# The transfers of the row maxima into q's blocks, issued by ScalarE in place of SyncE

### Which function is being tuned?

```python
h = tokens(x)                                    # 16x16 patches @ conv_w + bias, positions, class tokens
z = layernorm(h)
q, k, v = heads(z @ Wq.T + bq), heads(z @ Wk.T + bk), heads(z @ Wv.T + bv)   # 12 heads of 16
q, k = apply_rope(q), apply_rope(k)
scores = einsum('bhqd,bhkd->bhqk', q, k) / sqrt(16)
attn = softmax(where(causal, -inf, scores))
h = h + (attn @ v) @ Wo.T + bo
h = h + ffn(layernorm(h))    # patches: one MLP of 768; six class rows: two gated experts each
```

### What does the change do?

`send_m_rows` moves from SyncE's list to ScalarE's. It stays in slot 8. In ScalarE's list it stands behind the exponential of that slot, which belongs to the image before, and ahead of the rounding of rope's result, the copy of v and the other copies of the slot. Its wait for `s_m_rows`, the transfers and the semaphore that they raise stay as they are.

```diff
--- before.py
+++ after.py
-            def send_m_rows(image):
-                m, (pair, a) = image_no(image), image
-                sp.wait_ge(s_m_rows, m + 1)
-                to = qk[buffer_of(pair)]
-                for e in range(2):
-                    row = 64 * e + 3 * HD
-                    sp.dma_start(to[row:row + 2, 0, :, a * T:(a + 1) * T].bitcast(F32),
-                                 m_rows[e * H:(e + 1) * H, :].bitcast(F32)).then_inc(s_m[a], 16)
...
             def steps(pair):
                 for s in range(SLOTS):
-                    for i, _ in images_due(M_SEND_AT, pair, s):
-                        send_m_rows(i)
                     for q, part in pairs_due(BLOCKS_AT, pair, s):
                         qk_blocks(q, part)
...
+            def send_m_rows(image):        # ScalarE's
+                m, (pair, a) = image_no(image), image
+                act.wait_ge(s_m_rows, m + 1)
+                to = qk[buffer_of(pair)]
+                for e in range(2):
+                    row = 64 * e + 3 * HD
+                    act.dma_start(to[row:row + 2, 0, :, a * T:(a + 1) * T].bitcast(F32),
+                                 m_rows[e * H:(e + 1) * H, :].bitcast(F32)).then_inc(s_m[a], 16)
...
                 for s in range(SLOTS):
                     for i, p in images_due(SOFTMAX_AT, pair, s):
                         exps(i, p)
+                    for i, _ in images_due(M_SEND_AT, pair, s):
+                        send_m_rows(i)
                     for q, t in pairs_due(ROPE_HIGH_AT, pair, s):
                         rope_high(q, t)
```

### What does the profiler show before the change?

How to read it: one execution, slowest core, us unless ns; L and a number is a source line. 1 busy time by engine, 2 the same in 40 slices (tenths; PEclk the granted TensorE clock), 3 DMA queues, 4 the chain that set the end, 5 groups by cost and what they waited for, 6 DMA issues and landing times. The chain is left out here.

```text
span 1607.5 us, 44639 instructions
## 1 busy us (share of the span) xinstructions
PE 1474.3 (92%) x13094; PEld 1236.7 (77%) x13094; DVE 1167.5 (73%) x6064; ACT 658.9 (41%) x1465; POOL 831.0 (52%) x1950
## 2 busy tenths in 40 slices
PE   5789998999999999899999999999789999999978
PEld 4667777777777777777777777787589999999967
DVE  3578777886767878688677688876368888888851
ACT  1234454454444544454444454454333333333321
POOL 4345564554545556455455455553255666656530
PEclk9889999998999999999899999999989999999989
DMA  5567545665446654566554567444161111111100
GB/s 183 113 118 131 109 97 107 132 140 102 96 98 115 139 112 114 97 129 128 101 122 97 96 132 125 95 71 65 52 179 48 57 44 57 45 49 54 47 28 8
DMA packets 79139, 153.98 MB, mean 96 GB/s; under 512 B 12850, under 2 KB 53465, under 8 KB 78553
## 3 DMA queue, kind: packets, MB, share of 16 engines
q1 hardware_dynamic: 78906, 151.17, 43.9%
HBM read 59.47 MB, written 19.46 MB: 49 GB/s over the span
## 5 line engine op out<-in xcount | busy, mean ns | idle before, releaser
L659 ACT ACTIVATE probsT<-ps_t 128x536 f32<-128x536 f32 x384 | 235.2, 613 | 388.6 <-PE ps_t L550 388.6
L469 PE MATMUL ps_c<-conv_w,x 128*128 128x192 f32 (+1 forms) x1536 | 329.0, 347 | 20.4 <-POOL v L389 13.4
L774 DVE CUSTOM_DVE_ANT_0 junk<-ps_s,mask 128x128 f32<-128x128 f32 x768 | 218.7, 285 | 152.3 <-issue 150.0
L776 DVE CUSTOM_DVE_ANT_0 junk<-ps_s,mask 70x198 f32<-70x198 f32 x768 | 272.5, 355 | 0.2 <-issue 0.2
L1037 POOL TENSOR_TENSOR hidden_lo<-hidden,hidden_hi 128x384 fp32r<-128x384 f32 x192 | 199.4, 1058 | 132.9 <-DVE hidden_hi L1175 132.9
L469 PEld LDWEIGHTS ps_c<-conv_w,x 128*128 128x128 f32 (+1 forms) x1536 | 231.6, 174 | 45.9 <-issue 24.0
L439 POOL TENSOR_SCALAR_AFFINE_SELECT probsT<-probsT 128x256 f32<-128x256 f32 (+1 forms) x768 | 251.7, 347 | 0.0
L435 POOL TENSOR_TENSOR pool_carrier<-eps 1x1 f32<-1x1 f32 x384 | 71.0, 185 | 338.0 <-ACT probsT L659 337.7
L1123 ACT ACTIVATE hidden<-f_ps,b 128x384 f32<-128x384 f32 x192 | 111.8, 582 | 235.7 <-PE f_ps L1072 208.6
L1089 PE MATMUL f_ps<-w_parts,hidden_hi 128*128 128x384 f32 x576 | 182.2, 366 | 15.2 <-DVE result L1189 14.7
L534 PEld LDWEIGHTS ps_s<-qk 48*128 48x128 f32 (+1 forms) x1536 | 98.3, 164 | 116.2 <-issue 84.3
(11 more groups left out here) (154 smaller groups left out, 2961.1 us busy)
## 6 DMA issues: line engine op xcount, KB each, us to landing
x<-in_x SPq DMA_DIRECT2D x64, 594.0 KB, 5.8
qk<-qk_high SPq DMA_DIRECT2D x256, 148.5 KB, 5.6
qk<-qk_low SPq DMA_DIRECT2D x128, 148.5 KB, 7.6
hres<-h SPq DMA_DIRECT2D x32, 384.0 KB, 5.8
f_h<-h_patch SPq DMA_DIRECT2D x32, 288.0 KB, 2.9
out<-result SPq DMA_DIRECT2D x64, 96.0 KB, 1.7
h_patch<-hres SPq DMA_DIRECT2D x64, 91.5 KB
a<-in_a SPq DMA_DIRECT2D x2, 2880.0 KB
```

The lines of the kernel that those rows point to most:

```text
L469: mm = pe.matmul(ps_c[0:rows, t * D:(t + 1) * D], x[:, a, c, at:at + rows], conv_w[:, c, :], start=(c == 0), stop=(c == KC - 1))
L659: act.activation(probsT[:, p_slot(image, p), :, :], ps_t[:, :, 0:T + T1], ACT.Exp, scale=SCALE)\
L774: dve.tensor_tensor_reduce(junk[0:T0, e, 0:T0], ps_s[e][0:T0, 0:T0], mask0[:, :], -1.0, 1e38, ALU.add, ALU.min, negmax[0:T0, a, 0, e, p:p ...
L776: dve.tensor_tensor_reduce(junk[0:T1, e, T0:T0 + T], ps_s[e][0:T1, T0:T0 + T], mask1[:, :], -1.0, 1e38, ALU.add, ALU.min, negmax[0:T1, a, ...
```

### How fast was the old version?

| what | value |
|---|---|
| median of 3 runs | 1613.26 us (1605.61 to 1616.95) |
| the profiled execution, its own time | 1609.26 us |
| its span in the trace | 1607.5 us |
| mean granted clock of TensorE | 0.959 of full speed |
| TensorE, matmul, busy | 1474.3 us (92%) |
| VectorE busy | 1167.5 us (73%) |
| GpSimd busy | 831.0 us (52%) |
| ScalarE busy | 658.9 us (41%) |

### What happened to the run time?

New time over old: 1.015, so slower.

The changed kernel takes 1630.78 us (median of 4 runs, 1624.55 to 1637.35) against 1609.43 us before (median of 4, 1603.55 to 1616.95): a ratio of 1.015, 95% interval 1.0106 to 1.0193. The profiled execution of the changed kernel took 1625.03 us, 15.8 us more than that of before; each trace is of one execution.

What follows compares the result with a forecast made beforehand. The prediction took TensorE to set the pace. Delays of 0.76 to 1.35 us over 64 images gave 49 to 86 us at most; with half the lower figure absorbed, 1613 + 25 = 1638 us, range 1592 to 1678 us.

Steps and rivals of the forecast that it cites:

- the half: Estimate that slack in the chain absorbs half of the lower figure of 49 to 86 us, leaving about 25 us.
- TensorE stops 33.7 us for the row maxima and 6.8 us more before weight loads, 40.5 us in all: Attention stage: transposed scores stop 33.7 us over 26 images for row maxima, plus 6.8 us before 5 weight loads.
- The issue begins 0.76 to 1.35 us later, because it stands behind an exponential: ScalarE's list: the issue begins 0.76 us later overlapping the previous image's exponential, 1.35 us later if waiting for its end.
- So the first transposed scores stop for longer: TensorE's consumer of the row maxima begins 5.17 us after the old issue; elsewhere such a gap was already too short.
- The copy of v is held up, and TensorE's transpose into the same bank waits for it: Behind the issues, ScalarE's copy of v, from 615.62, is late; TensorE's transpose into the same bank needs it.
- Both delays are one shift, about 25 us with half absorbed: Late issue and late copy of v count once: 49 to 86 us over 64 images at most, about 25 us expected.
- The other side: ScalarE's own queue lands the small transfers sooner: Row maxima no longer share a queue with x and blocks; most of 40.5 us vanishes, about 1578 us; over 1% faster: 0.17.

### Why was the prediction right in its time, and half right in its reasons?

The main cause (images are worked on in pairs, an even and an odd one): the two issues of an odd image occupy ScalarE right ahead of its rounding of rope's result and its copy of v, and both come late. The kernel before with one copy of 0.5 us put at that place, and no transfer moved, took 1619.75 to 1637.05 us in three executions against a median of 1606.57 (ratio 1.0141, 1.0059 to 1.0223); the change itself has 1.015. In the traces of before and after, the body of the pipeline (images 4 to 56) is 11.4 us longer with TensorE as busy as it was, and 8.6 us of that are new stops for the copy of v. With the odd images' transfers alone on ScalarE the ratio was 1.0189 (1.0105 to 1.0274), with the even images' alone 1.0054 (1.0021 to 1.0088).

The time: forecast 1638 us, 25 us more; measured 1630.78 us, 21 us more. That the two are so near is luck in good part: the 25 us are half of 0.76 us for each image, where the issue came 0.10 to 0.19 us later and the copy of v some 0.3 us, in odd images alone, and no row stood behind the half. Point by point:

- *TensorE stops 33.7 us for the row maxima and 6.8 us more before weight loads, 40.5 us in all.* The sum is wrong: the 6.8 us are five of the same 26 stops, seen once more at the weight load that goes ahead of the product. What stood at stake was 33.7 us.
- *The issue begins 0.76 to 1.35 us later, because it stands behind an exponential.* This step failed. It begins 0.45 to 0.54 us after the start of the copy of the row maxima, where SyncE began at 0.35: 0.10 to 0.19 us later. The trace shows the issue at 617.82 and the exponential that stands ahead of it in the list at 618.49; here the issue did not wait for the arithmetic queued ahead of it. With the even images' issues alone on ScalarE the kernel lost 0.5%; whether by these 0.2 us or by ScalarE's 1.3 us for the issues, no run shows.
- *So the first transposed scores stop for longer.* In the trace of the change they do not: 33.1 us in all against 33.7 before.
- *The copy of v is held up, and TensorE's transpose into the same bank waits for it.* Right: 10.0 us in 28 stops against 1.1 us in 2, and the stretches of the pipeline that hold such a stop are 9.6 us longer in all.
- *Both delays are one shift, about 25 us with half absorbed.* The size was near, the way to it was not. With the copy of v late alone, TensorE stopped 11.4 us for it and the kernel took 1607.61 us against 1605.66, ratio 1.0028 (1.0 to 1.0057): a stop that lets the transfers catch up is given back at the next stop, for the stops for the row maxima fell from 33.7 to 24.1 us. The prediction left out the operation that takes this away, the rounding of rope's result, which the issues hold up as well, and for which the 12 transfers of 148.5 KB with q's and k's blocks wait, ahead of the next row maxima. With the rounding late alone by 0.5 us (two lines of ScalarE's list exchanged, nothing added) the kernel took 1649.6 us, ratio 1.029 (1.0248 to 1.0332), and the stops for the row maxima rose to 50.8 us. In the changed kernel both are late together, by some 0.3 us, so the stops for v are paid and nothing comes back.
- *The other side: ScalarE's own queue lands the small transfers sooner.* It does not. Where TensorE stopped for the row maxima (images 3 to 56), the scores began 5.5 to 7.3 us after the start of their copy, and 5.4 to 7.2 us before the change. The Trainium skill says in "DMA: Bandwidth & Descriptors", section "Issuing engines are not separate DMA queues", that transfers started by ScalarE, SyncE or GpSimd run on the same 16 DMA engines and interleave. The trace agrees: on a queue of their own, the row maxima's last packet was over within 2.77 us of the start of their copy for odd images, and a median of 5.39 us after it for even ones, which follow the blocks of the other queue. The same section of the Trainium skill says that issuing from several engines only saves the time to initiate a transfer. Here SyncE, which had that time to spare, saved it, and ScalarE had to find it.

No run shows a gain from SyncE's freedom, and for the odd images the profile of before shows a reason: after its two issues (613.94 to 615.27) it next began a blocks' transfer at 615.83, and that one waited for ScalarE's rounding, which ended at 615.72. The engine relieved was waiting for the engine burdened.

A long stop for the row maxima can cost more than itself, and that is seen in the clock. Stretches of the changed kernel around two stops for the row maxima, one of 1.62 us that ends at 605.30 and one of 1.00 us that ends at 709.71; columns are the stretch, its length, busy time (instructions) of TensorE, its weight loads, VectorE, ScalarE, GpSimd, then the granted clock as a share of 2.4 GHz, the DMA engines' busy share and GB/s:

```profile
598.50:603.50 5.00, 5.00 (x55) 4.01 (x55) 4.44 (x26) 3.57 (x8) 2.57 (x7) 1.00 0.94 151
603.50:605.30 1.80, 0.18 (x4) 0.01 (x2) 1.76 (x15) 0.00 (x0) 0.64 (x1) 1.00 0.99 314
605.30:610.00 4.70, 4.70 (x27) 3.79 (x31) 1.80 (x17) 1.23 (x2) 2.17 (x5) 0.64 0.26 80
610.00:617.38 7.38, 7.38 (x86) 5.88 (x88) 4.96 (x27) 2.99 (x9) 5.71 (x16) 1.00 0.00 1
...
706.00:709.70 3.70, 2.71 (x36) 1.94 (x32) 3.60 (x21) 1.38 (x3) 2.36 (x6) 1.00 0.82 214
709.70:714.50 4.80, 4.79 (x45) 3.83 (x45) 4.00 (x25) 1.68 (x4) 2.80 (x8) 1.00 0.31 104
...
781.40:786.10 4.70, 4.40 (x52) 3.51 (x52) 3.08 (x24) 2.02 (x5) 2.67 (x8) 1.00 0.02 7
```

After the longer stop the clock is 0.64 over 4.70 us, a mixture of 1.2 and 2.4 GHz; after the shorter one it stays at 2.4 GHz. The 4.70 us did work worth 0.64 of that, so the stop of 1.62 us cost about 1.7 us more (an estimate, 4.70 x 0.36). It is not so after every long stop: one of 2.60 us at a turn of the loop, which ends at 781.40, is followed by 4.70 us at 2.4 GHz (the last row). And the DMA engines are 0.99 busy while TensorE waits for two transfers of 9.3 KB.

Between the two profiled executions the clock makes next to no difference: its mean is 0.959 in both. It does elsewhere: of the change's other three executions, two of 1636.54 and 1637.35 us had 0.951 and 0.953, and with the rounding late alone all six had 0.941 to 0.952, where the kernel before, in its 17 executions beside them, had 0.954 to 0.971.

What stays open: how the 21 us split between v, the rounding and the even images' issue. The three do not simply add up, single executions differ by more than 10 us, and the trace of the change accounts for 9.6 us in fixed places and some 6 us in stretches that vary. The delays tried alone, 0.41 us for v and 0.50 us for the rounding, are also larger than the change's own 0.3 us, and the change with its issues put behind the rounding and the copy of v was not run.

### What carries over to other kernels?

Before giving an engine an issue of a transfer, look at what stands right behind it in that engine's list: 1.3 us of issue cost half a per cent where nothing urgent stood behind it, and over 1% where the next operations fed the pacing engine and the next transfers. A stop of the pacing engine is not a loss until it is known what catches up in it; price each delay alone, with a copy of the same length in its place. And a second issuing engine did not make a small transfer land sooner here, where the DMA engines were 0.82 to 0.99 busy around it in the two stops looked at.

### What did the runs show of the hardware that was not expected?

The issue of a transfer by ScalarE (a median of 619 ns for 9.3 KB) starts ahead of an activation that stands earlier in the list: 617.82 against 618.49, and 0.57 to 0.67 us ahead of the exponential in each of the images 1 to 57. It holds up what comes later in the list, not what is queued already.

At the turns of the loop (one every three pairs), ScalarE's first exponential came late when both images' transfers were on it, with 5.10 us without work at this turn, against 3.21 us before, where it waited for its scores. The changed kernel, its timeline on ScalarE:

```profile
573.57 0.21 ACT L687 ACTIVATE m_parts<-negmax 128x24 fp32r<-128x24 f32 x1
578.88 0.62 ACT L647 ACTIVATE probsT<-ps_t 128x536 f32<-128x536 f32 x1 [5.10 <-issue]
```

Seven such turns hold 35.6 us of ScalarE's idle time, and after four of them TensorE stopped for the exponential, 2.2 us in all. With only even or only odd images' transfers on ScalarE it is not seen. It can't be the main cause, since the odd images' transfers alone, without it, cost as much as the whole change; why it comes was not tried.
